# Attention loop of a four-layer kernel: each step ends with the output products of the step before it, the evictions move one step later, and the shifted queries go inside the last step of a phase

## The chip, the cores and the metric

The kernel is written in a language that gives every instruction to an engine by hand and orders engines with semaphores. It runs on one core of one Trainium2 chip. The engines are TensorE (matmul, PE in the rows; PEld is its weight load), VectorE (DVE), ScalarE (ACT), GpSimd (POOL) and the queue of SyncE (SP), which here only starts transfers. The metric is the device time of one execution in microseconds (us).

## The reference, cut to what matters

Four layers follow one another, each with a residual and a layernorm: a differential attention, a mixture of experts, a mixer with a convolution and cumulative sums, and a second mixture of experts. Only the first is touched. It works on 2 sequences of 1024 tokens of width 128, with 16 heads of two score maps each:

```python
q = (x @ Wq).reshape(b, s, 2 * H, hd)      # H = 16, hd = 4
k = (x @ Wk).reshape(b, s, 2 * H, hd)
v = (x @ Wv).reshape(b, s, H, 2 * hd)
q = rope(q).transpose(0, 2, 1, 3) * scaling
k = rope(k).transpose(0, 2, 1, 3)
scores = jnp.einsum('bhqd,bhkd->bhqk', q, k)
probs = jax.nn.softmax(scores, axis=-1)
probs = probs.reshape(b, H, 2, s, s)
w = probs[:, :, 0] - lam * probs[:, :, 1]
attn = jnp.einsum('bhqk,bhkd->bhqd', w, v)
```

That is 2 x 32 maps of 1024 x 1024 scores. Each has a maximum over its keys, an exponential and a product with the values; the sums that divide them come from a column of ones in the values.

## The kernel before, in words

The maps are worked off in 32 **phases**. A phase has one group of four maps (two heads of one sequence) and one half of the 1024 queries, 512 of them. It runs over 8 **steps**, one for each block of 128 keys; `PHASES` is 32, `KT` is 8, so there are 256 steps. In step (p, k), with running number s, this happens:

- `scores` (line 733) makes, for each of the four maps, the transposed scores of 128 keys against 512 queries. One matmul writes one of three PSUM banks, `ST`; the banks go round in a fixed order that the generator `st_order` lists, and `st_bank` makes a matmul wait until ScalarE has taken what stood in that bank three entries earlier. `m0` to `m3` below are the four maps of a step in the order of `ORDER`.
- `exponentials` (line 1121) on ScalarE turns a bank of `ST` into a slice of `E`, which has three buffers, one for each of the last three steps.
- `outputs` (line 743) multiplies the four slices of `E` of the step before, s-1, by the values. It adds into `PVp` (`PV` in the code), one PSUM bank that holds the whole phase. It is eight matmuls on the 32-column quarters of the array, since fp32 takes two passes; it waits for the last exponential of step s-1.
- `max_scores` (line 691) makes the untransposed scores of a later phase, in two halves of 512 keys, into one of two `SM` tiles of two banks each. `reduce_max` (line 1407) on VectorE takes the maximum over the 1024 keys. Two units of it lie in each step, 20 units ahead of the phase that uses them. The matmuls of `ST` and `SM` use opposite halves of the array's rows, so each `ST` matmul runs beside the `SM` matmul written behind it; here such two are called a **pair**.

Around a phase there are four more pieces. VectorE splits 16 maxima into two bf16 parts, `TM` (lines 1415 and 1417). `shifted_queries` (lines 707 and 709) puts queries and negated maxima into one bank of `ST`, and `take_shifted` (line 1114) casts them into `Q2`, the queries of the next phase. At the end of a phase `evacuate` (line 1100) copies `PVp` to `PVs`; the first `outputs` of the next phase waits for it. `turn_outputs` (line 718) transposes `PVs` into a bank of `ST`, and `take_outputs` (line 1107) copies it to `OT`.

TensorE, ScalarE and VectorE each follow a written order, and each is served in that order: an instruction that waits holds up those behind it. SyncE loads the keys and queries of a later group after `pv_step`, which `outputs` raises. In the kernel before, a step is in TensorE's order (the last two lines of it only at the end of a phase):

```python
scores(p, k, maps[0]); max_scores(n, 0)
scores(p, k, maps[1]); max_scores(n, 1)
outputs(*divmod(s - 1, KT))
scores(p, k, maps[2]); max_scores(n + 1, 0)
scores(p, k, maps[3]); max_scores(n + 1, 1)
if k == KT - 1 and p + 1 < PHASES:
    shifted_queries(p + 1)
```

Functions that the diff touches, and what calls them:

Of the kernel before, what the change touches and what calls it, by code (L numbers as in the profile page):

```python
# [47 lines left out]
KT = 8  # L48
PHASES = 2 * NG
# [1 line left out]
UNITS = 16  # L51
LEAD = 4
NE = 3
OUT_STEP = 2
QH = QT // 2
AA = (0, 2, 3, 1)
ORDER = ((2, 3, 0, 1), (0, 1, 2, 3))
# [3 lines left out]
def st_order():  # L61

    yield "shift", 0, 0, 0
    for p in range(PHASES):
        for k in range(KT):
            if p and k == OUT_STEP:
                yield "out", p - 1, 0, 0
            for aa in ORDER[k % 2]:
                yield "exp", p, k, aa
            if (p, k) == VEC_AT:  # L70
                yield "vec", 0, 0, 0
        if p + 1 < PHASES:
            yield "shift", p + 1, 0, 0
    yield "out", PHASES - 1, 0, 0


ST_AT = {what: n for n, what in enumerate(st_order())}


# [34 lines left out]
def program(nc, ctx, a, out):  # L114
    def sb(name, shape, dt=F32):
        return ctx.enter_context(nc.sbuf_tensor(name, shape, dt))
# [20 lines left out]
    shift = sb("shift", [P, NT])  # L137
# [510 lines left out]
    def _(pe):  # L648
# [30 lines left out]
        def max_scores(n, h):  # L679

            p, m = divmod(n, UNITS)
            g, half = divmod(p, 2)
            aa = AA[m % 4]
            qt = QH * half + m // 4
            if h == 0:
                if m == 0 and half == 0:
                    pe.wait_ge(kq_loaded[g % GB], 128 * (g // GB + 1))
                if n >= 2:
                    pe.wait_ge(sm_taken, n - 1)
            r = slice(2 * RH * (aa // 2), 2 * RH * (aa // 2 + 1))  # L690
            ins = pe.matmul(SM[n % 2][:, C * h:C * (h + 1)], QG[g % GB][r, P * qt:P * (qt + 1)],  # L691
                            KG[g % GB][r, aa % 2, C * h:C * (h + 1)], start=True, stop=True)
            if h == 1:
                ins.then_inc(sm_ready, 1)

        def st_bank(n):

            if n >= 3:
                pe.wait_ge(st_taken, n - 2)
            return ST[n % 3]  # L700

        def shifted_queries(p):

            g, half = divmod(p, 2)
            pe.wait_ge(tm_ready, p + 1)
            bank = st_bank(ST_AT["shift", p, 0, 0])
            pe.matmul(bank[:], identb[:], QG[g % GB][:, C * half:C * (half + 1)], start=True, stop=True)
            for q in range(QH):
                ins = pe.matmul(bank[:, P * q:P * (q + 1)], TM[p % 2][:, q, :, :].rearrange("p a r -> p (a r)"),  # L709
                                identb[:], start=False, stop=True, skip_group_check=True)  # L710
            ins.then_inc(st_ready, 1)

        def turn_outputs(p):

            pe.wait_ge(pv_evac, p + 1)
            bank = st_bank(ST_AT["out", p, 0, 0])
            for q in range(QH):
                ins = pe.transpose(bank[:, P * q:P * (q + 1)], PVs[p % 2][:, P * q:P * (q + 1)], ident[:])
            ins.then_inc(st_ready, 1)

        def turn_vectors():
            pe.wait_ge(in_v, IN_V)
            bank = st_bank(ST_AT["vec", 0, 0, 0])
            pe.transpose(bank[:, 0:R_N], VR[:], ident[0:R_N, 0:R_N]).then_inc(st_ready, 1)

        def scores(p, k, aa):

            g = p // 2
            if k == 0 and aa == ORDER[0][0]:
                pe.wait_ge(st_taken, ST_AT["shift", p, 0, 0] + 1)  # L730
            bank = st_bank(ST_AT["exp", p, k, aa])
            r = slice(2 * RH * (aa // 2), 2 * RH * (aa // 2 + 1))
            pe.matmul(bank[:], KG[g % GB][r, aa % 2, P * k:P * (k + 1)], Q2[p % 2][r, :],  # L733
                      start=True, stop=True).then_inc(st_ready, 1)

        def outputs(p, k):
            g = p // 2
            pe.wait_ge(st_taken, ST_AT["exp", p, k, ORDER[k % 2][3]] + 1)
            if k == 0 and p:
                pe.wait_ge(pv_evac, p)  # L740
            for aa in range(4):
                v0 = (NB * NH * k + 2 * g + aa // 2) * VD
                ins = pe.matmul(PV[RH * aa:RH * (aa + 1), :], Vw[:, v0:v0 + RH],  # L743
                                E[(KT * p + k) % NE][:, aa, :], start=(k == 0), stop=(k == KT - 1))
            ins.then_inc(pv_step, 1)
# [7 lines left out]
        for s in range(STEPS):  # L753
            p, k = divmod(s, KT)
            n = UNITS + LEAD + 2 * s
            more = n < PHASES * UNITS
            if p and k == OUT_STEP:
                turn_outputs(p - 1)
            maps = ORDER[k % 2]
            scores(p, k, maps[0])  # L760
            if more:
                max_scores(n, 0)
            scores(p, k, maps[1])
            if more:
                max_scores(n, 1)
            if s:
                outputs(*divmod(s - 1, KT))
            scores(p, k, maps[2])
            if more:
                max_scores(n + 1, 0)  # L770
            scores(p, k, maps[3])
            if more:
                max_scores(n + 1, 1)
            if (p, k) == VEC_AT:
                turn_vectors()
            if k == KT - 1 and p + 1 < PHASES:
                shifted_queries(p + 1)
        outputs(PHASES - 1, KT - 1)
        turn_outputs(PHASES - 1)

# [286 lines left out]
    def _(act):  # L1067
# [22 lines left out]
        def take_vectors():  # L1090
            n = ST_AT["vec", 0, 0, 0]
            act.wait_ge(st_ready, n + 1)
            act.copy(VC[:], ST[n % 3][:, 0:R_N]).then_inc(st_taken, 1)

        def evacuate(p):

            act.wait_ge(pv_step, KT * (p + 1))
            if p >= 2:
                act.wait_ge(st_taken, ST_AT["out", p - 2, 0, 0] + 1)
            act.copy(PVs[p % 2][:], PV[:]).then_inc(pv_evac, 1)  # L1100

        def take_outputs(p):

            g, half = divmod(p, 2)
            n = ST_AT["out", p, 0, 0]
            act.wait_ge(st_ready, n + 1)
            act.copy(OT[:, QH * half:QH * (half + 1), g, :, :],
                     ST[n % 3][:].rearrange("p (q a r) -> p q a r", q=QH, a=4)[:, :, :, 0:VD]).then_inc(st_taken, 1)

        def take_shifted(p):  # L1110

            n = ST_AT["shift", p, 0, 0]
            act.wait_ge(st_ready, n + 1)
            act.copy(Q2[p % 2][:], ST[n % 3][:]).then_inc(st_taken, 1)  # L1114

        def exponentials(p, k, aa):
            s, n = KT * p + k, ST_AT["exp", p, k, aa]
            if aa == ORDER[k % 2][0] and s >= NE:
                act.wait_ge(pv_step, s - NE + 1)
            act.wait_ge(st_ready, n + 1)  # L1120
            act.activation(E[s % NE][:, aa, :], ST[n % 3][:], ACT.Exp).then_inc(st_taken, 1)  # L1121

        take_shifted(0)
        for p in range(PHASES):
            for k in range(KT):
                if p and k == OUT_STEP:
                    take_outputs(p - 1)
                for aa in ORDER[k % 2]:
                    exponentials(p, k, aa)
                if p and k == 0:  # L1130
                    evacuate(p - 1)
                if (p, k) == VEC_AT:
                    take_vectors()
            if p + 1 < PHASES:
                take_shifted(p + 1)
            if p == 4:
                act.wait_ge(lam_sum, 1)
                act.activation(lams[:, 2:4], lams[:, 0:2], ACT.Exp).then_inc(lam_exp, 1)
# [706 lines left out]
```

## Time and profile before

| what | value |
|---|---|
| time, median of 3 runs | 1282.84 us (1278.05 to 1283.1) |
| time of the profiled execution | 1284.92 us |
| span of the profiled execution, first to last instruction | 1283.1 us |
| mean granted TensorE clock over the span | 0.911 of full speed |
| PE busy | 1011.9 us (79%) |
| DVE busy | 930.7 us (73%) |
| ACT busy | 765.3 us (60%) |
| POOL busy | 210.8 us (16%) |
| chain that ended last, by engine | PE 49%, ACT 19%, DVE 17%, issue 8%, POOL 4%, DMA 2% |

The profiled execution's time is 1.8 us above its span; that is what lies around the first and the last instruction. Busy shares are means over four layers with different limits, so the attention has to be read from its own stretch. In the span's 40 slices it takes the slices from about 69 to 789 us. "The chain that ended last" follows the work back from the last instruction, at each step to what released it.

### The profile page before, as it was taken

To read this page: it belongs to the slowest core of one execution; us is meant where nothing else is said; L and a number is where in the kernel's file an instruction comes from. 1 tells how busy PE (TensorE), PEld (TensorE's weight loads), DVE (VectorE), ACT (ScalarE), POOL (GpSimd) and SP (SyncE) were. 2 spreads that over 40 slices of the span, in tenths; PEclk is the share of its full clock that TensorE was granted. 3 is DMA by queue.
4 is the path that set the end of the run, shared out by engine and by line. 5 is a ranking of instruction groups with operands and counts; after the bars stand their busy time and mean duration, and the time that the engine had idled before them with its cause. 6 is when DMAs were issued, how large, how long until landed. Compare 5 with 4: busy or idle time off the path is not lost.

```text
span 1283.1 us, 18625 instructions
## 1 busy us (share of the span) xinstructions
PE 1011.9 (79%) x6184; PEld 416.6 (32%) x6185; DVE 930.7 (73%) x1420; ACT 765.3 (60%) x1563; POOL 210.8 (16%) x207
## 2 busy tenths in 40 slices
PE   6688888888888888888888887359999382968990
PEld 2212222222222222222222223345666271545660
DVE  6888888888888888888888884725555469373334
ACT  2267788777777878787877775324444451531333
POOL 7300000000000000000000000351222223054562
PEclk9589999999999999999999998559999785878995
DMA  4479910000000000000000001911111210001433
GB/s 139 159 190 214 158 32 13 10 4 13 13 1 14 13 11 3 14 13 1 14 13 1 1 1 42 319 59 28 36 33 34 72 35 1 1 29 36 120 88 99
DMA packets 76818, 66.59 MB, mean 52 GB/s; under 512 B 9387, under 2 KB 66112, under 8 KB 76744
## 3 DMA queue, kind: packets, MB, share of 16 engines
q1 hardware_dynamic: 70647, 53.91, 17.5%
q0 software_dynamic: 6096, 11.71, 3.1%
q8 instruction: 44, 0.72, 0.2%
q14 instruction: 31, 0.25, 0.1%
HBM read 34.93 MB, written 33.04 MB: 53 GB/s over the span
## 4 chain that ended last, share of the span: by engine, by line
PE 49%; ACT 19%; DVE 17%; issue 8%; POOL 4%; DMA 2%; SPq 1%; DVEq 0%; POOLq 0%; ACTq 0%
PE PVp L743 19%; ACT E L1121 15%; PE ST L733 10%; DVE mx L1407 7%; PE SM L864 6%; PE SM L1035 3%; POOL xslots L584 3%; PE ST L1045 2%; PE SM L691 2%; DVE XS L1488 1%; PE PVp L881 1%; ACT PVs L1100 1%; ACT Q L1114 1%; DVE U L1646 1%; DVE stats L1473 1%
## 5 line engine op out<-in xcount | busy, mean ns | idle before, releaser
L1407 DVE TENSOR_REDUCE mx<-SM 128x1 f32<-128x1024 f32 x512 | 608.7, 1221 | 97.7 <-PE SM L691 92.9
L1121 ACT ACTIVATE E<-ST 128x512 f32<-128x512 f32 x1024 | 539.6, 601 | 147.8 <-PE ST L733 147.8
L733 PE MATMUL ST<-Q,KG 64*128 64x512 bf16 x1024 | 315.2, 383 | 61.8 <-ACT E L1121 30.5
L691 PE MATMUL SM<-KG,QG 64*128 64x512 bf16 x1024 | 331.1, 392 | 9.5 <-DVE mx L1407 8.7
L743 PE MATMUL PVp<-E,Vw 128*32 128x512 f32 x2048 | 273.7, 606 | 33.9 <-ACT PVs L1100 20.6
L584 POOL DMA_INDIRECT xslots<-XI,idx x64 | 63.5, 993 | 835.0 <-DVE idx L1560 816.3
L733 PEld LDWEIGHTS ST<-Q,KG 64*128 64x128 bf16 x1024 | 73.8, 94 | 370.8 <-ACT E L1121 312.7
L691 PEld LDWEIGHTS SM<-KG,QG 64*128 64x128 bf16 x1024 | 73.0, 94 | 65.4 <-DVE mx L1407 55.3
L743 PEld LDWEIGHTS PVp<-E,Vw 128*32 128x32 f32 x2048 | 41.4, 108 | 114.1 <-ACT E L1121 93.8
L1642 DVE TENSOR_TENSOR A<-SM,B 128x512 f32<-128x512 f32 x39 | 27.0, 692 | 69.5 <-PE SM L864 69.5
L1227 ACT ACTIVATE A<-A 128x512 f32<-128x512 f32 x39 | 24.6, 632 | 78.3 <-DVE A L1642 78.3
L597 POOL DMA_INDIRECT orows<-YE,oid x39 | 37.8, 970 | 113.0 <-ACT YE L1237 112.2
L640 POOL DMA_INDIRECT orows<-KF,oid x48 | 45.7, 953 | 38.0 <-ACT KF L1328 27.6
L864 PE MATMUL SM<-W1A,XT 128*128 x78 | 43.8, 644 | 8.3 <-DVE U L1646 7.0
L881 PE MATMUL PVp<-W,GT 128*128 x312 | 41.5, 276 | 0.9 <-ACT YE L1237 0.6
L864 PE MATMUL SM<-W1B,XT 128*128 x78 | 40.8, 604 | 0.0
L1035 PE MATMUL SM<-XET,wg 128*88 128x320 f32 x128 | 40.1, 459 | 0.0
L881 PEld LDWEIGHTS PVp<-W,GT 128*128 128x128 f32 x312 | 37.9, 192 | 1.6 <-issue 1.6
L1321 ACT ACTIVATE HS<-SM 88x320 f32<-88x320 f32 x32 | 13.9, 433 | 39.8 <-PE SM L1035 39.8
L1768 DVE TENSOR_TENSOR H<-HS,SM 88x320 f32<-88x320 f32 x32 | 15.4, 483 | 29.5 <-ACT HS L1321 29.5
L785 PE MATMUL SM<-ident,XS 128*128 128x128 f32 x48 | 10.1, 348 | 29.7 <-DVE XS L1488 29.7
L1114 ACT CAST Q<-ST 128x512 bf16<-128x512 f32 x32 | 18.9, 592 | 23.6 <-PE ST L709 23.6
(311 smaller groups left out, 1109.3 us busy)
## 6 DMA issues: line engine op xcount, KB each, us to landing
xslots<-XS SPq DMA_DIRECT2D x4, 2064.0 KB, 34.8
xslots<-XS SPq DMA_DIRECT2D x1, 3096.0 KB, 11.6
QG<-qrows SPq DMA_DIRECT2D x64, 48.0 KB
KG<-krows SPq DMA_DIRECT2D x64, 48.0 KB
XE<-xslots SPq DMA_DIRECT2D x39, 64.5 KB, 1.8
VF<-xslots SPq DMA_DIRECT2D x16, 129.0 KB, 2.3
orows<-XS POOLq DMA_DIRECT2D x4, 512.0 KB, 7.6
W1A<-in_W1a SPq DMA_DIRECT2D x8, 256.0 KB, 6.7
```

The costliest lines, as they stand in the source:

```text
L584: pool.indirect_dma_start(dst[:, :], bass.IndirectOffsetOnAxis(ap=idx[:, t, k:k + 1].bitcast(U32), axis=0), XI[:, t, k, :], None, bounds_c ...
L597: pool.indirect_dma_start(orows0[:, :], bass.IndirectOffsetOnAxis(ap=oid0[:, b:b + 1].bitcast(U32), axis=0), YE0[:, b, :], None, bounds_ch ...
L640: pool.indirect_dma_start(orows[:, :], bass.IndirectOffsetOnAxis(ap=oid[0:n, b, r:r + 1].bitcast(U32), axis=0), YE[0:n, b, r, :], None, bo ...
L691: ins = pe.matmul(SM[n % 2][:, C * h:C * (h + 1)], QG[g % GB][r, P * qt:P * (qt + 1)], KG[g % GB][r, aa % 2, C * h:C * (h + 1)], start=Tru ...
L733: pe.matmul(bank[:], KG[g % GB][r, aa % 2, P * k:P * (k + 1)], Q2[p % 2][r, :], start=True, stop=True).then_inc(st_ready, 1)
L743: ins = pe.matmul(PV[RH * aa:RH * (aa + 1), :], Vw[:, v0:v0 + RH], E[(KT * p + k) % NE][:, aa, :], start=(k == 0), stop=(k == KT - 1))
L864: ins = pe.matmul(BK[2 * h + y], XT0[:, h, :], w[:, bass.ds(e, 1), :].rearrange("p e f -> p (e f)"), start=True, stop=True)
L881: ins = pe.matmul(BK[7][:, 0:P], GT0[:, h, f, :], W2[:, bass.ds(e, 1), f, :].rearrange("p e d -> p (e d)"), start=(f == 0), stop=(f == 3))
L1035: ins = pe.matmul(BK[2 * f + y][0:FT, 0:CAPN], wg1[:, b, y, FT * f:FT * (f + 1)], XET[:, b % 2, :], start=True, stop=True)
L1114: act.copy(Q2[p % 2][:], ST[n % 3][:]).then_inc(st_taken, 1)
L1121: act.activation(E[s % NE][:, aa, :], ST[n % 3][:], ACT.Exp).then_inc(st_taken, 1)
L1407: dve.reduce_max(mx[p % 2][:, m // 4, aa:aa + 1], SM[n % 2][:], AX).then_inc(sm_taken, 1)
```

## The change

Four things change in the order; no instruction is added or taken away.

1. `outputs` of step s-1 moves from the middle of step s (between m1 and m2) to its end (behind m3).
2. `shifted_queries` and `take_shifted` move from behind the last step of a phase to the middle of that step, between m1 and m2; their bank turns in the order of `ST` move with them.
3. `evacuate` moves from the end of step k = 0 of the next phase to the middle of its step k = 1, between the second and the third exponential.
4. `turn_outputs` and `take_outputs` move from the start of step k = 2 to the start of step k = 3 (`OUT_STEP`).

```diff
-OUT_STEP = 2
+OUT_STEP = 3
...
         for k in range(KT):
             if p and k == OUT_STEP:
                 yield "out", p - 1, 0, 0
-            for aa in ORDER[k % 2]:
+            for m, aa in enumerate(ORDER[k % 2]):
+                if k == KT - 1 and m == 2 and p + 1 < PHASES:
+                    yield "shift", p + 1, 0, 0
                 yield "exp", p, k, aa
             if (p, k) == VEC_AT:
                 yield "vec", 0, 0, 0
-        if p + 1 < PHASES:
-            yield "shift", p + 1, 0, 0
...
             scores(p, k, maps[1])
             if more:
                 max_scores(n, 1)
-            if s:
-                outputs(*divmod(s - 1, KT))
+            if k == KT - 1 and p + 1 < PHASES:
+                shifted_queries(p + 1)
             scores(p, k, maps[2])
             if more:
                 max_scores(n + 1, 0)
             scores(p, k, maps[3])
             if more:
                 max_scores(n + 1, 1)
+            if s:
+                outputs(*divmod(s - 1, KT))
             if (p, k) == VEC_AT:
                 turn_vectors()
-            if k == KT - 1 and p + 1 < PHASES:
-                shifted_queries(p + 1)
...
-                for aa in ORDER[k % 2]:
+                for m, aa in enumerate(ORDER[k % 2]):
+                    if k == KT - 1 and m == 2 and p + 1 < PHASES:
+                        take_shifted(p + 1)
+                    if p and k == 1 and m == 2:
+                        evacuate(p - 1)
                     exponentials(p, k, aa)
-                if p and k == 0:
-                    evacuate(p - 1)
                 if (p, k) == VEC_AT:
                     take_vectors()
-            if p + 1 < PHASES:
-                take_shifted(p + 1)
```

In the rows below a name's number is its buffer. First TensorE in the whole of step k = 1 of the first phase, as it was:

```order
L733 MATMUL ST2<-Q20,KG0 128x512
L691 MATMUL SM0<-KG0,QG0 128x512
L733 MATMUL ST0<-Q20,KG0 128x512
L691 MATMUL SM0<-KG0,QG0 128x512
L743 MATMUL PVp<-E0,Vw 32x512 x4
L733 MATMUL ST1<-Q20,KG0 128x512
L691 MATMUL SM1<-KG0,QG0 128x512
L733 MATMUL ST2<-Q20,KG0 128x512
L691 MATMUL SM1<-KG0,QG0 128x512
```

The same place in the changed kernel:

```order
L733 MATMUL ST2<-Q20,KG0 128x512
L691 MATMUL SM0<-KG0,QG0 128x512
L733 MATMUL ST0<-Q20,KG0 128x512
L691 MATMUL SM0<-KG0,QG0 128x512
L733 MATMUL ST1<-Q20,KG0 128x512
L691 MATMUL SM1<-KG0,QG0 128x512
L733 MATMUL ST2<-Q20,KG0 128x512
L691 MATMUL SM1<-KG0,QG0 128x512
L743 MATMUL PVp<-E0,Vw 32x512 x4
```

The products with E0, the exponentials of step 0, stood between the first two and the last two pairs and now stand behind the fourth pair. Next, TensorE at the end of the first phase (lines 707 and 709 are `shifted_queries`), as it was:

```order
L743 MATMUL PVp<-E0,Vw 32x512 x4
L733 MATMUL ST1<-Q20,KG0 128x512
L691 MATMUL SM1<-KG1,QG1 128x512
L733 MATMUL ST2<-Q20,KG0 128x512
L691 MATMUL SM1<-KG1,QG1 128x512
L707 MATMUL ST0<-QG0,identb 128x512
L709 MATMUL ST0<-identb,TM1 128x128 x4
L733 MATMUL ST1<-Q21,KG0 128x512
L691 MATMUL SM0<-KG1,QG1 128x512
L733 MATMUL ST2<-Q21,KG0 128x512
L691 MATMUL SM0<-KG1,QG1 128x512
L743 MATMUL PVp<-E1,Vw 32x512 x4
```

And now:

```order
L733 MATMUL ST2<-Q20,KG0 128x512
L691 MATMUL SM0<-KG1,QG1 128x512
L733 MATMUL ST0<-Q20,KG0 128x512
L691 MATMUL SM0<-KG1,QG1 128x512
L707 MATMUL ST1<-QG0,identb 128x512
L709 MATMUL ST1<-identb,TM1 128x128 x4
L733 MATMUL ST2<-Q20,KG0 128x512
L691 MATMUL SM1<-KG1,QG1 128x512
L733 MATMUL ST0<-Q20,KG0 128x512
L691 MATMUL SM1<-KG1,QG1 128x512
L743 MATMUL PVp<-E0,Vw 32x512 x4
L733 MATMUL ST1<-Q21,KG0 128x512
```

The shifted queries stood behind the last pair of the phase, with m0 of the next phase next; now two pairs and the products stand between them and that m0 (the first row that reads Q21). Last, ScalarE at the start of the second phase (line 1100 is `evacuate`, line 1107 `take_outputs`), as it was:

```order
L1121 ACTIVATE E2<-ST1 128x512
L1121 ACTIVATE E2<-ST2 128x512
L1121 ACTIVATE E2<-ST0 128x512
L1121 ACTIVATE E2<-ST1 128x512
L1100 COPY PVs0<-PVp 128x512
L1121 ACTIVATE E0<-ST2 128x512
L1121 ACTIVATE E0<-ST0 128x512
L1121 ACTIVATE E0<-ST1 128x512
L1121 ACTIVATE E0<-ST2 128x512
L1107 COPY OT<-ST0 128x4x36
L1121 ACTIVATE E1<-ST1 128x512
```

And now:

```order
L1121 ACTIVATE E0<-ST2 128x512
L1121 ACTIVATE E0<-ST0 128x512
L1100 COPY PVs0<-PVp 128x512
L1121 ACTIVATE E0<-ST1 128x512
L1121 ACTIVATE E0<-ST2 128x512
L1121 ACTIVATE E1<-ST0 128x512
L1121 ACTIVATE E1<-ST1 128x512
L1121 ACTIVATE E1<-ST2 128x512
L1121 ACTIVATE E1<-ST0 128x512
L1107 COPY OT<-ST1 128x4x36
L1121 ACTIVATE E2<-ST2 128x512
```

The copy of PVp stood behind the four exponentials into E2 (step k = 0) and now stands behind the first two into E0 (step k = 1); the copy to OT stands four exponentials later.

## Rows read from the trace of the kernel before

**Rows 1.** Waits, 100 to 780 us: us in total, times, longest us.
```profile
PEld ST L733 <- ACT E L1121: 298.1, 460, 0.8
PEld PVp L743 <- ACT E L1121: 87.4, 182, 0.9
```

**Rows 2.** Chain that ended last, one plain step: start us, us, what.
```profile
437.62 1.07 PE PVp L743 x8
438.69 0.33 PE ST L733
439.04 0.45 ACT E L1121
439.54 0.60 ACT E L1121
```

**Rows 3.** Timeline of plain steps, all engines: start us, us, engine, work, [idle before, releaser].
```profile
439.04 2.06 ACT L1121 ACTIVATE E<-ST 128x512 f32<-128x512 f32 x4 [0.49 <-PE ST L733]
439.29 2.36 DVE L1407 TENSOR_REDUCE mx<-SM 128x1 f32<-128x1024 f32 x2 [0.20 <-PE SM L691]
439.69 0.39 PE L733 MATMUL ST<-Q,KG 64*128 64x512 bf16 x1 [0.16 <-ACT E L1121]
```

**Rows 4.** Timeline, starts of the products L743 around a phase's end.
```profile
425.47 0.16 PEld L743 LDWEIGHTS PVp<-E,Vw 128*32 128x32 f32 x8 [0.39 <-ACT E L1121]
429.05 0.16 PEld L743 LDWEIGHTS PVp<-E,Vw 128*32 128x32 f32 x8 [0.42 <-issue]
432.18 1.07 PE L743 MATMUL PVp<-E,Vw 128*32 128x512 f32 x8 [0.66 <-ACT PVs L1100]
435.06 0.16 PEld L743 LDWEIGHTS PVp<-E,Vw 128*32 128x32 f32 x8 [0.23 <-ACT OT L1107]
```

**Rows 5.** Casts of the shifted queries L1114 over the run: ns, first and last start.
```profile
L1114 ACT CAST Q<-ST x32: 586/592/592, 69.2 to 763.7; 128x512 bf16<-128x512 f32 x32
```

**Rows 6.** Timeline, shifted queries at a phase's end and the next phase's first pairs.
```profile
427.01 0.39 PE L707 MATMUL ST<-QG,identb 128*128 128x512 bf16 x1
427.24 0.39 PE L709 MATMUL ST<-identb,TM 128*128 128x128 bf16 x4
427.87 0.59 ACT L1114 CAST Q<-ST 128x512 bf16<-128x512 f32 x1
428.51 0.39 PE L733 MATMUL ST<-Q,KG 64*128 64x512 bf16 x1 [0.89 <-ACT Q L1114]
428.74 0.38 PE L733 MATMUL ST<-Q,KG 64*128 64x512 bf16 x1
```

**Rows 7.** Timeline, ScalarE at the eviction of a phase's products.
```profile
430.47 1.08 ACT L1121 ACTIVATE E<-ST 128x512 f32<-128x512 f32 x2 [0.39 <-PE ST L733]
431.44 0.59 ACT L1100 COPY PVs<-PVp 128x512 f32<-128x512 f32 x1
```

**Rows 8.** Timeline, the turned outputs and their copy.
```profile
433.71 0.66 PE L718 MATMUL ST<-ident,PVs 128*128 128x128 f32 x4
434.30 0.39 PE L733 MATMUL ST<-Q,KG 64*128 64x512 bf16 x1
434.57 0.28 ACT L1107 COPY OT<-ST 128x144 f32<-128x144 f32 x1
```

**Rows 9.** Timeline, VectorE around a split of the maxima.
```profile
422.03 1.23 DVE L1407 TENSOR_REDUCE mx<-SM 128x1 f32<-128x1024 f32 x1 [0.20 <-PE SM L691]
423.63 4.75 DVE L1407 TENSOR_REDUCE mx<-SM 128x1 f32<-128x1024 f32 x4
```

**Rows 10.** Stretches: us, busy time by engine, granted clock (PEclk), DMA share, GB/s.
```profile
68.00:80.00 12.00, 10.66 (x58) 2.33 (x57) 9.08 (x9) 7.70 (x15) 0.00 (x0) 0.71 1.03 209
100.00:780.00 680.00, 585.08 (x4136) 149.65 (x4132) 584.59 (x544) 540.53 (x1065) 0.00 (x0) 1.00 0.14 26
```

**Rows 11.** Timeline, the first products L743, inside the first of these stretches.
```profile
73.18 1.90 PE L743 MATMUL PVp<-E,Vw 128*32 128x512 f32 x8
```

**Rows 12.** Waits of the SyncE queue over the run.
```profile
SPq L399 <- PE PVp L743: 439.5, 12, 38.9
```

## Prediction

> **What bounds the kernel now.** The attention first: the busy shares of the page are means over four layers, and the change lies in one. In the 680 us inside it no engine is full: TensorE 585 us, VectorE 585, ScalarE 541 [rows 10]. So a chain of waits sets the pace, and the waits say which: TensorE for an exponential before a score matmul (298 us), and before the output products (87 us) [rows 1]. These times overlap other work, so what they cost has to be read from the chain that ended last. In a plain step it goes round once through four pieces [rows 2]: the products of step s-1 start, and 1.42 us later (1.07 + 0.33 and 0.02 of hand-over) the exponential of m2 starts, since the matmul of m2 stands behind the products; the exponential of m3 starts 0.50 later; 0.64 after that the next products start, which need it. 1.42 + 0.50 + 0.64 = 2.56 us. ScalarE is idle 0.49 us of such a step, VectorE 0.20 [rows 3].
>
> A phase has eight such steps and three longer ones among them. The products start at 425.47, 429.05, 432.18, 435.06 [rows 4] and 437.62 [rows 2]: 3.58, 3.13, 2.88 and 2.56 us. The first is long by 1.02 (the next phase's m0 waits for the cast of the queries), the second by 0.57 (the products wait for the eviction), the third by 0.32 (the transposes). 8 x 2.56 + 1.91 = 22.39 us; the casts, 32 of them from 69.2 to 763.7 us, give 694.5 / 31 = 22.40 [rows 5].
>
> **A plain step after the change.** The products of s-1 then stand behind m3 of step s, and what they need was ready long before. The new round: the matmul of m3 uses the bank that m0 had, so it waits for the exponential of m0. Such a matmul starts 0.65 us after the exponential that frees its bank (439.04 to 439.69 [rows 3], there m1 of the next step behind m2). The products follow that pair. From them to the next step's m0, and to its exponential, is 1.42 again, as m0 now stands where m2 stood.
>
> The piece that the present round does not have is the way from a pair to the products when nothing is waited for. One place a phase shows it: the second pair of a new phase starts at 428.74 [rows 6], the products at 429.05 behind "issue" [rows 4], 0.31 us. Below, it is the distance of two pairs, 0.23 (428.51 to 428.74); above, the whole "issue" of 0.42. I take 0.31, since it is the same pair of instructions without a wait. The round is 0.65 + 0.31 + 1.42 = 2.38 us against 2.56: one exponential's 0.50 leaves it, and the switch, now hidden behind that exponential, enters.
>
> A rule speaks against this. The Trainium skill, page "TensorEngine Tiling (Array Packing)", section "Key Properties", says that changing the tiling mode, not just the tile, drains TensorE; the products use 128*32 tiles and the pairs 64*128. A full drain, to the end of the pair's record of 0.38 us [rows 6], would make the round 2.45 and the gain some 28 us by an estimate; the 0.31 of the row is less than the record, so a part only seems to be paid here.
>
> **The three long steps after it.** Shifted queries: their bank turn between m1 and m2 shifts the ring by one, so m3 waits for the exponential of m1, 0.50 later than m0's: +0.50. The work itself (0.31 to switch, then from 427.01 to at most 427.63 [rows 6], then m2 and 0.23 to m3) is 0.23 + 0.31 + 0.62 + 0.23 = 1.39 after m0, while m3 waits until 0.41 + 0.50 + 0.65 = 1.56 (0.41 from a matmul to its exponential: its record of 0.39 and 0.02). Hidden, with 0.17 to spare. The cast now comes one exponential behind m1 and is done 0.64 after its start (427.87 to 428.51), long before the next phase's m0 behind the products: the old 1.02 goes.
>
> Eviction: the products at k = 1 wait for a copy that ScalarE starts two exponentials after m0, 0.97 us (430.47 to 431.44 [rows 7]); the products start 0.74 after the copy does (432.18). 1.71 instead of 0.65 + 0.31 = 0.96: +0.75, more than now. Transposes: 433.71 to 434.30, 0.59 [rows 8], now on the round ahead of m0, and m0 of the step that long later: +0.59. Their copy starts at most 0.86 after them (434.57), in the shade of m0's matmul. Sum 0.50 + 0.75 + 0.59 = 1.84, against 1.91.
>
> **Sum.** A phase takes 8 x 2.38 + 1.84 = 20.88 us. Over the run 255 intervals save 0.18, 45.9 us, and 31 phase ends 0.07, 2.2 us: 48 us. The profiled execution, 1284.92 us, would become 1237; it lies 2.1 above the median of the runs shown, so against the median I say **1235 us**, 3.7% faster.
>
> **What rests on cover.** VectorE has 16 reductions of 1.18 (two in 2.36 [rows 3]) and a split that costs 0.42 (422.03 to 423.63 [rows 9], less 1.18): 19.30 of 20.88 us. In plain steps it is left 0.02. The second unit's first matmul stands ahead of m3 and waits for the reduction of the unit before the last, so a late VectorE can hold up m3, the products and with them ScalarE. How late it may be: a unit in the first two pairs is reduced 0.25 after the first of them gives its exponential (439.04 to 439.29 [rows 3]), 0.66 after m0; the reduction before it started 1.18 earlier and its tile is free after 1.23 [rows 9], 0.71 after m0, while m3 waits for its bank until 0.41 + 0.65 = 1.06. That leaves 0.35 of the split's 0.42, and the longer steps give VectorE time to catch up, so I take nothing for it; without the cover it is 0.42 x 32 = 13 us. SyncE's loads wait for the products of a phase's end, now about 1 us later in a step; it waits for them 12 times, 36.6 us on average [rows 12], so the loads stay far ahead. Downstream layers start earlier and do the same.
>
> **Rivals.** *The switch is hidden* as the spacing of pairs, 0.23. The round would be 2.30, less than VectorE's 2.36; a phase then lies between 8 x 2.30 + 1.84 = 20.24 and 8 x 2.36 + 1.84 = 20.72, at 20.5 or 1.9 x 32 = 61 us: 1222. For it: the 0.31 was read at a phase's start, just behind a wait, and may belong to that place; against it: no other row has the switch without a wait, and this one has 0.31.
>
> *The switch costs all of 0.42.* Round 2.49, 255 x 0.07 + 2 = 20 us: 1263. "Issue" is idle time of the load port, not of the array; that speaks against it.
>
> *The split is not covered*: 13 us less gain, 1248.
>
> *Nothing is gained*: if the bank or the maxima already held the present round and the exponential before the products only seemed to, the time stays near 1283. Against it: the four pieces of the chain add up to the step to 0.01 us.
>
> *Slower, by the clock.* The granted clock was 0.71 of full between 68 and 80 us, a stretch that begins at the lower level of 1.2 GHz, after TensorE had been waiting for VectorE; the first products took 1.90 us there [rows 10, 11] against 1.07. If the new order fell to that level, a step would take at least 0.83 more, 3.21 us, 0.65 above the present one. It decides from about a fifth of the steps on (0.18 / 0.83); with half of them the time is 1283 + 128 x 0.65 - 127 x 0.18 = 1343. Against it: the clock was 1.00 all the way from 100 to 780 us [rows 10] with the same ring of banks and longer waits than the new order has. The Trainium skill, page "TensorE: Matmul & The Clock Gate", section on a second failure mode, tells of a kernel whose clock went up and down while its matmuls cycled through PSUM banks with small idle gaps; the present order has such gaps and no row of it shows that.
>
> **Chances.** The forecast 0.66, with a range of its own from 1228 to 1242; the switch hidden 0.10; the split open 0.08; the switch at 0.42 0.06; nothing 0.06; the clock 0.04. The measurement tells about 0.5% (6 us) from no change: faster 0.90, same 0.06, slower 0.04. The range that leaves out about 2 in 10 takes in the forecast, the open split and most of the hidden switch: 1219 to 1249.
>
> **What the changed profile should show.** Casts of the queries 20.9 us apart. In plain steps, products 2.38 apart, behind "issue" and not behind an exponential, 0.31 after the last pair; ScalarE idle 0.3 rather than 0.49, VectorE almost none. The wait of a score matmul for the cast gone; the wait of the products for the eviction longer, about 0.75 a phase beyond the plain round. I am wrong if the pair-to-products distance is not 0.31, if VectorE holds up m3 in many steps, or if the three long steps add more than about 2 us.

## The result and the profile after

| kernel | median | runs | ratio to the kernel before, 95% interval |
|---|---|---|---|
| before | 1282.97 us (1278.05 to 1285.07) | 4 | 1 |
| after the change | 1251.82 us (1247.02 to 1254.96) | 4 | 0.9754 [0.9736, 0.9771] |

The change makes the kernel 31 us faster, 2.5%. The forecast was 48 us and 1235, with a range from 1219 to 1249. The direction was right, and the gain came out at two thirds; the time lies 3 us above the range.

The casts of the queries, answering to [rows 5], give the length of a phase:

```profile
L1114 ACT CAST Q<-ST x32: 586/592/593, 66.8 to 730.0; 128x512 bf16<-128x512 f32 x32
```

(730.0 - 66.8) / 31 = 21.39 us, against 22.40 before and 20.88 forecast. A phase is a microsecond shorter, and half a microsecond longer than it was to be; 31 x 0.51 is 16 us, nearly all of the 17 that the forecast missed by. The starts of the products, from the timeline of TensorE, say which steps hold the half microsecond (start, us, instruction, idle before and what ended it; answering to [rows 4]):

```profile
405.88 0.16 PEld L743 LDWEIGHTS PVp<-E,Vw 128*32 128x32 f32 x8 [0.23 <-issue]
408.82 0.16 PEld L743 LDWEIGHTS PVp<-E,Vw 128*32 128x32 f32 x8 [0.23 <-issue]
411.28 0.16 PEld L743 LDWEIGHTS PVp<-E,Vw 128*32 128x32 f32 x8 [0.23 <-issue]
414.47 1.07 PE L743 MATMUL PVp<-E,Vw 128*32 128x512 f32 x8 [0.66 <-ACT PVs L1100]
416.92 0.16 PEld L743 LDWEIGHTS PVp<-E,Vw 128*32 128x32 f32 x8 [0.23 <-issue]
419.96 0.16 PEld L743 LDWEIGHTS PVp<-E,Vw 128*32 128x32 f32 x8 [0.23 <-issue]
422.42 0.16 PEld L743 LDWEIGHTS PVp<-E,Vw 128*32 128x32 f32 x8 [0.23 <-issue]
```

A plain step is 2.46 us (419.96 to 422.42), where 2.38 was forecast. The step with the shifted queries is 2.94 (to 408.82), the one with the eviction 3.19 (to 414.47), and the one with the transposes 3.04 (to 419.96). In a plain step the products now wait for "issue" (time in which the engine waited for nothing that the profile shows) and no longer for an exponential. The waits of 100 to 740 us (in total, times, longest) show the same, and answer to [rows 1]:

```profile
PEld ST L733 <- ACT E L1121: 302.2, 477, 1.0
DVE mx L1407 <- PE SM L691: 53.4, 89, 0.8
PEld PVp L743 <- issue: 47.3, 209, 0.2
PEld PVp L743 <- ACT E L1121: 28.0, 30, 0.9
PE PVp L743 <- ACT PVs L1100: 20.0, 30, 0.7
```

The products wait for ScalarE 30 times, once a phase, at the eviction. What makes a plain step 0.08 longer is in the chain, one round of it (start, us, what; answering to [rows 2]):

```profile
420.04 1.00 PE PVp L743 x8
421.03 0.33 PE ST L733
421.36 0.02 issue
421.38 0.02 ACTq L1120
421.40 0.04 issue
421.45 0.61 ACT E L1121
422.05 0.05 issue
422.10 0.39 PE ST L733
422.49 0.00 PE SM L691
422.49 1.00 PE PVp L743 x8
```

Between the end of m0's matmul (421.36) and its exponential (421.45) stands a row that the round before did not have: ACTq L1120, an instruction of ScalarE's queue that does nothing but wait. Line 1120 is the wait for the score matmul. In [rows 2] the exponential of m2 came 0.02 us after its matmul's end; here the exponential of m0 comes 0.09 after it. The rest of the 0.08 is a hundredth between pair and products. On the timeline m0's matmul starts at 420.96, and its exponential 0.49 later:

```profile
420.96 0.39 PE L733 MATMUL ST<-Q,KG 64*128 64x512 bf16 x1
421.45 2.06 ACT L1121 ACTIVATE E<-ST 128x512 f32<-128x512 f32 x4 [0.39 <-PE ST L733]
```

The reason is in `exponentials`: the first exponential of a step has two waits.

```python
if aa == ORDER[k % 2][0] and s >= NE:
    act.wait_ge(pv_step, s - NE + 1)
act.wait_ge(st_ready, n + 1)
act.activation(E[s % NE][:, aa, :], ST[n % 3][:], ACT.Exp).then_inc(st_taken, 1)
```

In the built program the wait written first stays on the activation, and the second becomes an instruction of its own ahead of it. There are 253 of these, one for each step from the fourth on:

```profile
L1120 ACTq EVENT_SEMAPHORE  x253: 17/17/17, 75.3 to 750.4; - x127
```

The kernel before has them too:

```profile
L1120 ACTq EVENT_SEMAPHORE  x253: 17/17/17, 78.4 to 782.9; - x127
```

But there the round went through m2, whose exponential has one wait; m0's matmul ran while ScalarE was still busy with m2 and m3 (the four exponentials of [rows 3] follow each other without a gap), so the detour did not lie on the round. The theory is then: **the separate wait**, about 0.065 us (0.09 less 0.02, but for rounding) in each of 255 intervals, 17 us, is what is missing. Rivals: **VectorE**, which is almost without idle time, holds up m3; or **behind the switch**, a matmul right after the products ends later, whatever waits for it.

### The profile page after: what moved, and what is told of

Same layout as the page of the kernel before. It is cut to its first block, busy times and chain, and to the rows that moved or that the text cites. A ratio compares the mean times of both kernels' runs of the same rounds, so it can differ in the third digit from the quotient of the medians.

```text
span 1245.2 us, 18625 instructions
## 1 busy us (share of the span) xinstructions
PE 1002.0 (80%) x6184; PEld 412.0 (33%) x6185; DVE 924.2 (74%) x1420; ACT 764.6 (61%) x1563; POOL 210.7 (17%) x207
## 4 chain that ended last, share of the span: by engine, by line
PE 55%; ACT 17%; DVE 12%; issue 8%; POOL 3%; DMA 3%; SPq 1%; ACTq 0%; DVEq 0%; POOLq 0%
PE PVp L743 21%; ACT E L1121 14%; PE ST L733 14%; PE SM L864 6%; PE SM L1035 3%; POOL xslots L584 2%; DVE mx L1407 2%; PE ST L1045 2%; PE ST L718 2%; DVE XS L1488 1%; PE PVp L881 1%; ACT PVs L1100 1%; DVE stats L1473 1%; DVE U L1646 1%; PE SM L957 1%
## 5 line engine op out<-in xcount | busy, mean ns | idle before, releaser
L1407 DVE TENSOR_REDUCE mx<-SM 128x1 f32<-128x1024 f32 x512 | 602.6, 1219 | 73.5 <-PE SM L691 61.3
L691 PE MATMUL SM<-KG,QG 64*128 64x512 bf16 x1024 | 341.9, 392 | 5.6 <-DVE mx L1407 4.0
L743 PE MATMUL PVp<-E,Vw 128*32 128x512 f32 x2048 | 272.9, 604 | 20.7 <-ACT PVs L1100 20.6
L743 PEld LDWEIGHTS PVp<-E,Vw 128*32 128x32 f32 x2048 | 41.3, 108 | 80.8 <-issue 50.5
L1114 ACT CAST Q<-ST 128x512 bf16<-128x512 f32 x32 | 18.9, 592 | 24.3 <-PE ST L709 24.3
```

What stands on the lines that cost most here:

```text
L1407: dve.reduce_max(mx[p % 2][:, m // 4, aa:aa + 1], SM[n % 2][:], AX).then_inc(sm_taken, 1)
```

## The experiments

**The two waits in the other order.** The program then has the wait for the products, now on line 1120, on the separate instruction, and the wait for the matmul on the exponential.

```diff
-            if aa == ORDER[k % 2][0] and s >= NE:
-                act.wait_ge(pv_step, s - NE + 1)
             act.wait_ge(st_ready, n + 1)
+            if aa == ORDER[k % 2][0] and s >= NE:
+                act.wait_ge(pv_step, s - NE + 1)
```

> The changed kernel with the two waits of m0's exponential written in the other order, so that the long-satisfied wait for the products of three steps ago becomes the separate instruction and the wait for the score matmul stays on the exponential. Theory 'separate wait': the exponential of m0, now on the round, starts 0.48 us after its matmul, where one with a single wait takes 0.42, because the wait that ends last sits on an instruction of its own; swapped, the plain round falls from 2.455 to 2.39 us, 0.065 x 255 = 16.6 us, from 1252 to about 1235. Rival 'VectorE': the reductions, almost without idle time, hold up m3; swapping changes nothing, 1252. Rival 'behind the switch': a matmul right after the products ends later, whatever waits for it; nothing changes, 1252.

Measured: 1237.02 us, ratio to the kernel before 0.9627 [0.9605, 0.9649]; that is 15 us less than the changed kernel, from two lines in another order. Timeline of a plain step, then the casts and the separate waits:

```profile
313.85 0.39 PE L733 MATMUL ST<-Q,KG 64*128 64x512 bf16 x1
314.08 0.38 PE L733 MATMUL ST<-Q,KG 64*128 64x512 bf16 x1
314.28 2.06 ACT L1121 ACTIVATE E<-ST 128x512 f32<-128x512 f32 x4 [0.33 <-PE ST L733]
314.93 0.39 PE L733 MATMUL ST<-Q,KG 64*128 64x512 bf16 x1
315.25 0.16 PEld L743 LDWEIGHTS PVp<-E,Vw 128*32 128x32 f32 x8 [0.23 <-issue]
```

```profile
L1114 ACT CAST Q<-ST x32: 585/593/594, 70.2 to 718.4; 128x512 bf16<-128x512 f32 x32
L1120 ACTq EVENT_SEMAPHORE  x253: 17/17/17, 77.4 to 737.0; - x127
```

From m0's matmul to its exponential (313.85 to 314.28) it is now 0.43, where the changed kernel had 0.49. A phase is (718.4 - 70.2) / 31 = 20.91 us: the forecast of 20.88, which holds once its missing piece is taken out. There are still 253 separate waits; satisfied early, they cost nothing that these rows show. "Behind the switch" falls with it, as m0 still follows the products.

**The kernel before, with a second wait on the round.** The same wait for old products is written ahead of m2's exponential too.

```diff
-            if aa == ORDER[k % 2][0] and s >= NE:
+            if aa in (ORDER[k % 2][0], ORDER[k % 2][2]) and s >= NE:
                 act.wait_ge(pv_step, s - NE + 1)
```

> The kernel before, with the same wait for the products of three steps ago put a second time in each step, ahead of the exponential of m2, which is on the round there; it is satisfied long before. Separate wait: 0.065 us per step, 255 x 0.065 = 16.6 us, from 1283 to about 1299. VectorE and behind the switch: a wait that is satisfied costs nothing, 1283.

Measured: 1299.25 us, ratio 1.0121 [1.0104, 1.0138]. The products of two plain steps, and the piece of the chain between them:

```profile
305.26 0.16 PEld L743 LDWEIGHTS PVp<-E,Vw 128*32 128x32 f32 x8 [0.39 <-ACT E L1121]
307.88 0.16 PEld L743 LDWEIGHTS PVp<-E,Vw 128*32 128x32 f32 x8 [0.39 <-ACT E L1121]
```

```profile
306.33 0.33 PE ST L733
306.66 0.02 issue
306.69 0.02 ACTq L1120
306.70 0.04 issue
306.75 0.39 ACT E L1121
```

The step grows from 2.56 to 2.62. A wait that had long been satisfied costs the old kernel 16 us, since it pushes the one that matters onto its own instruction.

**Half the maxima.** In the changed kernel the reduction reads `SM[n % 2][:, 0:C]`, 512 of 1024 keys, which takes half of VectorE's reading away.

> The changed kernel with the maxima taken over 512 of the 1024 keys, which leaves out half of VectorE's reading (the maximum is then over half the keys). VectorE: if the reductions hold up m3, the plain round falls to the 2.38 us of the forecast, 1235 or less. Separate wait and behind the switch: VectorE is not what the round waits for, so the time stays at 1252 within 0.5%.

Measured: 1245.30 us, ratio 0.9700 [0.9684, 0.9716]; 6.5 us less than the changed kernel, just beyond the 0.5% that was allowed. The phase did not change:

```profile
L1114 ACT CAST Q<-ST x32: 586/592/593, 64.6 to 727.4; 128x512 bf16<-128x512 f32 x32
```

(727.4 - 64.6) / 31 = 21.38 us against 21.39. In the profiled executions (1244.84 and 1247.02 us) the whole difference of 2.2 us is there before the first cast (64.6 and 66.8), where 20 reductions run ahead of the first phase. VectorE is not what the phases wait for. The other 4 us between the medians are not in these two executions; the same prologue ended at 66.8 us in the changed kernel and at 70.2 with the waits swapped, so it varies by some 3 us, and why stays open.

**Half the maxima with the waits swapped**, where a plain step leaves VectorE 0.03 us. Here the rival has something for it. In the swapped kernel the `SM` matmul ahead of m3 waits for VectorE. It starts at 314.55 and ends, by its record of 0.39 us, just as m3 starts (314.93). Its weight load:

```profile
314.54 0.09 PEld L691 LDWEIGHTS SM<-KG,QG 64*128 64x128 bf16 x1 [0.36 <-DVE mx L1407]
```

> The changed kernel with the waits swapped and the maxima taken over 512 of the 1024 keys, which leaves out half of VectorE's reading. If VectorE has no part in the round of 2.39 us and the split is covered, a phase stays at 20.91 us, and only the 20 reductions ahead of the first phase get shorter, as between the changed kernel and the one with half the maxima (6 us): about 1231. Rival: VectorE, 19.30 of 20.91 us of a phase busy, holds up m3 in some steps; then a phase falls below 20.8 and the time below 1227.

Measured: 1227.90 us, ratio 0.9573 [0.9555, 0.9592], 9 us less than with the waits swapped alone.

```profile
L1114 ACT CAST Q<-ST x32: 585/593/594, 62.3 to 711.0; 128x512 bf16<-128x512 f32 x32
```

A phase is 20.93 us against 20.91, and the first cast 7.9 us earlier (62.3 against 70.2). So VectorE does not hold up m3 in this round either, its split of the maxima is covered, and in the profiled executions (1230.36 and 1236.91 us) the gain is again in front of the first phase.

**The eviction put back** to the end of step k = 0 in the changed kernel.

```diff
-                    if p and k == 1 and m == 2:
-                        evacuate(p - 1)
                     exponentials(p, k, aa)
+                if p and k == 0:
+                    evacuate(p - 1)
```

> The changed kernel with the eviction put back to the end of step k = 0; all else stays. The forecast priced the moved eviction at 0.75 us a phase, as the products of k = 1 wait for it. Put back, it starts when the last products of the phase end, about 0.13 us after ScalarE is free, and the products of k = 1 wait for nothing: 0.6 us less a phase, 31 x 0.6 = 19 us, from 1252 to about 1233. Rival: ScalarE waits at the head of its order for the products to end, so the exponentials behind it come later by as much as the products gain, 1252.

Measured: 1233.67 us, ratio 0.9615 [0.9599, 0.9631], 18 us less than the changed kernel; 1233 was expected, and the rival's 1252 is out. The products around the eviction:

```profile
301.14 0.16 PEld L743 LDWEIGHTS PVp<-E,Vw 128*32 128x32 f32 x8 [0.23 <-issue]
303.73 0.16 PEld L743 LDWEIGHTS PVp<-E,Vw 128*32 128x32 f32 x8 [0.23 <-issue]
```

The step takes 2.59 us instead of 3.19, and its products no longer wait for the copy. The moved eviction is the part of the change that costs. With the products at the step's end, the copy can run right behind the last exponential of k = 0, beside the first pairs of k = 1, and is over 0.86 us before the products need it:

```profile
302.28 0.59 ACT L1100 COPY PVs<-PVp 128x512 f32<-128x512 f32 x1
```

**The products alone.** The kernel before with only `outputs` at the end of the step.

```diff
-            if s:
-                outputs(*divmod(s - 1, KT))
             scores(p, k, maps[2])
...
                 max_scores(n + 1, 1)
+            if s:
+                outputs(*divmod(s - 1, KT))
```

> The kernel before with only the output products moved to the end of the step; the shifted queries stay behind the last step, the eviction at the end of k = 0, the transposes at k = 2. Plain steps of 2.455 us as in the changed kernel; the step at the phase's end grows to about 3.75, since products, shifted queries, cast and the next m0 now follow one another; the products of k = 1 wait for nothing. 21.6 us a phase by the rows, 25 us less, about 1258. Rival: without the moved queries the products gain nothing, as the phase's end takes it all back, 1283.

Measured: 1259.05 us, ratio 0.9818 [0.9796, 0.9841]. Around a phase's end:

```profile
308.06 0.16 PEld L743 LDWEIGHTS PVp<-E,Vw 128*32 128x32 f32 x8 [0.23 <-issue]
311.81 0.16 PEld L743 LDWEIGHTS PVp<-E,Vw 128*32 128x32 f32 x8 [0.23 <-issue]
314.40 0.16 PEld L743 LDWEIGHTS PVp<-E,Vw 128*32 128x32 f32 x8 [0.23 <-issue]
317.45 0.16 PEld L743 LDWEIGHTS PVp<-E,Vw 128*32 128x32 f32 x8 [0.23 <-issue]
```

The phase's end takes 3.75, as expected; the step with the eviction takes 2.59, the one with the transposes 3.05. The time is within 1 us of the 1258 expected, and the rival's 1283 is out.

**The shifted queries alone**, moved between m1 and m2 of the last step in the kernel before; their bank turn in `st_order` and their cast on ScalarE move with them (TensorE's part of the edit is shown).

```diff
             if s:
                 outputs(*divmod(s - 1, KT))
+            if k == KT - 1 and p + 1 < PHASES:
+                shifted_queries(p + 1)
             scores(p, k, maps[2])
...
-            if k == KT - 1 and p + 1 < PHASES:
-                shifted_queries(p + 1)
```

> The kernel before with only the shifted queries and their cast moved between m1 and m2 of the last step of a phase. The wait of the next m0 for the cast goes (1.02 us a phase), and the ring of banks shifted by one gives back some 0.75: 0.27 x 31 = 8 us less, about 1274. Rival: the cast was hidden by other waits, 1283.

Measured: 1274.06 us, ratio 0.9928 [0.9908, 0.9949], 9 us less than before; 8 were expected, and the rival's 1283 is out. The step at the phase's end takes 3.27 instead of 3.58 [rows 4]:

```profile
311.63 0.16 PEld L743 LDWEIGHTS PVp<-E,Vw 128*32 128x32 f32 x8 [0.39 <-ACT E L1121]
314.90 0.16 PEld L743 LDWEIGHTS PVp<-E,Vw 128*32 128x32 f32 x8 [0.40 <-ACT E L1121]
```

So the parts are: products 24 us; the shifted queries on top of them, with the transposes at k = 3, another 25 (1259.05 to 1233.67), where alone they gave 9; the late eviction minus 18.

**Both repairs together**: waits swapped and the eviction at the end of k = 0.

> Both edits together: the two waits of m0's exponential swapped, and the eviction at the end of step k = 0. Separate wait, with the two gains on different pieces of the round: 16.6 and 19 us add up, a phase of 20.36 us, about 1217. Rival 'VectorE binds now': its 16 reductions and the split fill 19.30 of 20.36 us of a phase, and in plain steps it has 0.03 us left; if it holds up m3 now, a part of the gain is lost and the time stays at 1225 or more.

Measured: 1217.32 us, ratio 0.9493 [0.9476, 0.9511]; it beats both kernels, the one before by 66 us. The two gains add up, and the rival's 1225 or more is out:

```profile
L1114 ACT CAST Q<-ST x32: 585/593/594, 69.3 to 702.7; 128x512 bf16<-128x512 f32 x32
```

(702.7 - 69.3) / 31 = 20.43 us a phase, 0.07 more than expected, of which VectorE needs 19.30. Where the 0.07 lies was not tested.

## Why the prediction was wrong, point by point

- **What bounds the kernel, and what leaves the round**: right. The exponential of m3 left it. The products waited for an exponential 182 times [rows 1] and now do so 30 times, at the eviction.
- **From a pair to the products, 0.31**: right, 0.32 (422.10 to 422.42). Two pairs without a switch are 0.23 apart (313.85 to 314.08 with the waits swapped), so the switch costs 0.09. The shifted queries, bf16 on the whole array, also come 0.31 after the pair ahead of them in the changed kernel (407.11 to 407.42), so it does not take the fp32 of the products to see it. The rivals "hidden" and "all of 0.42" are both out. The Trainium skill, page "TensorEngine Tiling (Array Packing)", section "Key Properties", states that a change of tiling mode drains TensorE. The trace has 0.32, short of the 0.38 that a wait for the end of the pair's record would have made; as the profile models where a matmul ends, what part of the 0.09 is a drain stays open.

```profile
407.11 0.38 PE L733 MATMUL ST<-Q,KG 64*128 64x512 bf16 x1
407.42 0.39 PE L707 MATMUL ST<-QG,identb 128*128 128x512 bf16 x1
```

- **From the exponential of m0 to m3, 0.65**: right, 0.65.
- **"From them to the next step's m0, and to its exponential, is 1.42 again, as m0 now stands where m2 stood"**: wrong, the step that failed. It is 1.49 (419.96 to 421.45), and 0.65 + 0.32 + 1.49 is the step of 2.46. m0 stands where m2 stood on TensorE, but its exponential is not the same instruction on ScalarE: it has a second wait, and the one that ends last is the separate one. 0.07 x 255 is 18 us, and the miss is 17. The price stood in the trace of the kernel before: once a phase m0 comes right behind the cast, and its exponential starts 0.49 us after its matmul at 428.51 [rows 6], not 0.42. The forecast did not take in this row:

```profile
429.00 1.09 ACT L1121 ACTIVATE E<-ST 128x512 f32<-128x512 f32 x2 [0.54 <-PE ST L733]
```

  The Trainium skill, page "Perfetto Trace Analysis", section "Identifying Dependency Chains", notes that instructions that wait for several engines may get EventSemaphore instructions ahead of them; the trace has 253 of them, here with both waits for one engine, TensorE, on two semaphores, and swapping the two waits shows what one costs.
- **The three long steps**: right. Above 2.46 they are 0.73, 0.58 and 0.48, 1.79 against 1.84. What the forecast did not ask is what the eviction would cost left where it was: 0.13, not 0.75.
- **Cover of the split, and VectorE**: right; half the reading changed no phase, with the waits in either order.
- **The loads**: right; SyncE still waits for the products 12 times, 34.6 us on average against 36.6 [rows 12] (total, times, longest):

```profile
SPq L399 <- PE PVp L743: 415.2, 12, 37.3
```

- **The clock**: 1.00 from 100 to 740 us, as the stretch shows (us, busy PE, PEld, DVE, ACT, POOL, granted clock, DMA, GB/s), so the slower rival is out:

```profile
100.00:740.00 640.00, 573.82 (x4069) 147.00 (x4069) 572.54 (x540) 530.66 (x1046) 0.00 (x0) 1.00 0.15 26
```

- **The range** held a missing cover and a hidden switch, but no cost for the engine at the other end of the hand-over; each hand-over had been taken as a constant. One such cost was enough to leave it. None of the three signs of being wrong that the forecast named came about (0.32 from pair to products, no hold by VectorE, long steps of 1.79): the step that failed was not among those it doubted.

## What to carry to other kernels

When a change moves a chain from one instruction to its neighbour, price the neighbour by its own rows, with its own waits; two instances of one line need not be alike. Where an instruction has two waits, write the one that ends last so that it stays on the instruction (here: first), and check in the trace which wait became a row of its own. And a part of a change that only goes along with the rest, like the later eviction here, is worth a run in which it stays where it was.

## What the runs showed of the hardware that was not expected

A wait that stands on an instruction of its own on ScalarE costs about 0.065 us when it is the last to be satisfied: 0.02 until its record, 0.017 for it and 0.04 until the exponential, where a wait on the exponential itself takes 0.02 in all. Satisfied early it costs nothing that a run could show: with the waits swapped m0's exponential starts 0.43 us after its matmul, with one wait it was 0.42. In a loop of 256 steps the late one is 1.2 to 1.3% of this kernel's time, in both kernels: 1299.25 against 1283.03 us, and 1251.82 against 1237.02.
